# Constants of an attention and FFN layer: one semaphore for each consumer, projection weights in column slices, later loads behind the first tile

### What is the reference?

```python
h = layernorm(x)
q, k, v = h @ Wq + bq, h @ Wk + bk, h @ Wv + bv
q, k = rotary(q), rotary(k)
ctx = softmax(causal(q @ k.T / sqrt(64))) @ v
x = x + layernorm(ctx @ Wo + bo)
# W_real and W_imag (512 x 512) are unfolded from small factors G1, G2
r, i = split(layernorm(x), 2)
f = concat([r @ W_real.T - i @ W_imag.T + bias_real, r @ W_imag.T + i @ W_real.T + bias_imag])
x = x + layernorm(f)
```

### Which lines change?

Each constant gets a semaphore of its own or with what is used beside it, and each consumer waits for that one. The projection weights come in three slices of 512 columns, two DMAs each, and each group of tile 0 waits for its slice. The zero fill of the key tile, the output bias and weights and the FFN bias move on GpSimd behind the first two entries of its list, which make x tile 0 ready for the transpose. `plan()` gets other assumed arrival times.

```diff
--- before.py
+++ after.py
@@ -188,7 +188,7 @@
         if n < NTILES * 27:
             g, r = divmod(n, 27)
             nb, m = divmod(r, 9)
-            if (m or free) and ready(("xtc", g), ("wq",)):
+            if (m or free) and ready(("xtc", g), ("wq", nb)):
                 out.append((g + r / 27.0 + kn["c"] - (0.3 if m else 0), "qkv", (g, nb, m)))
         g = pos["qt"]
         if g < NTILES and free and ready(("rotp", g, 1)):
@@ -237,9 +237,10 @@
         return out
 
     s_pair = [1]
-    done[("wq",)] = 33000.0
+    for nb in range(3):
+        done["wq", nb] = 18000.0 + 8000.0 * nb
     for g in range(min(X_BUFS, NTILES)):
-        done["x", g] = 5000.0 + 1500.0 * g
+        done["x", g] = 5000.0 if g == 0 else 19000.0 + 3000.0 * g
     sp_log = []
     t = 0.0
     events = sorted(done.values())
@@ -377,8 +378,8 @@
     nc = bass.Bass("TRN2", target_bir_lowering=False)
 
     x_d = nc.dram_tensor("x", [NSEQ, T, D], F32, kind="ExternalInput").ap()
-    wqkv_d = nc.dram_tensor("wqkv", [D, 1536], F32, kind="ExternalInput").ap()
-    wo_d = nc.dram_tensor("wo", [D, D], F32, kind="ExternalInput").ap()
+    wqkv_t = nc.dram_tensor("wqkv", [D, 1536], F32, kind="ExternalInput")
+    wo_t = nc.dram_tensor("wo", [D, D], F32, kind="ExternalInput")
     bqkv_t = nc.dram_tensor("bqkv", [1, 1536], F32, kind="ExternalInput")
     bo_t = nc.dram_tensor("bo", [1, D], F32, kind="ExternalInput")
     bffn_t = nc.dram_tensor("bffn", [1, D], F32, kind="ExternalInput")
@@ -473,7 +474,9 @@
             return st.enter_context(nc.semaphore(name))
 
 
-        s_const, s_castc, s_wqkv, s_wo = sem("const_in"), sem("castc_in"), sem("wqkv_in"), sem("wo_in")
+        s_g2, s_tab, s_eye, s_g1, s_wo = sem("g2_in"), sem("tables_in"), sem("eye_in"), sem("g1_in"), sem("wo_in")
+        s_bq, s_bo, s_bf = sem("bqkv_in"), sem("bo_in"), sem("bffn_in")
+        s_wq = [sem(f"wqkv_in{k}") for k in range(3)]
         s_xf = [sem(f"xf_in{k}") for k in range(X_BUFS)]
         s_y = [sem(f"y_out{k}") for k in range(X1_BUFS)]
 
@@ -527,7 +530,7 @@
                         t.wait_ge(e_wg[0], 8)
                         t.wait_ge(e_wg[1], 8)
 
-            t.wait_ge(s_castc, 16 * 5)
+            t.wait_ge(s_g1, 16 * 2)
             for part in range(2):
                 t.wait_ge(v_gl, part + 1)
                 for m in range(4):
@@ -555,7 +558,9 @@
                         if nb == 0:
                             t.wait_ge(v_xt, g + 1)
                             if g == 0:
-                                t.wait_ge(s_wqkv, 16 * 8)
+                                t.wait_ge(s_bq, 16)
+                        if g == 0:
+                            t.wait_ge(s_wq[nb], 16 * 2)
                         wait_bank(ev[:3])
                         t.matmul(o, r128[:], bqkvb[:, nb * 512:(nb + 1) * 512], start=True, stop=False)
                     else:
@@ -580,6 +585,7 @@
                             if g == 0:
                                 t.wait_ge(e_wg[0], 8)
                                 t.wait_ge(e_wg[1], 8)
+                                t.wait_ge(s_bf, 16)
                         wait_bank(ev[:3])
                         t.matmul(o, r128[:], bffnb[:, nb * 512:(nb + 1) * 512], start=True, stop=False)
                     else:
@@ -599,7 +605,7 @@
                     t.wait_ge(g_rot, 3 * (g + 1))
                     t.wait_ge(a_sq, 2 * (g + 1))
                     if g == 0:
-                        t.wait_ge(s_const, 16 * 3)
+                        t.wait_ge(s_eye, 16)
                     wait_bank(ev)
                     for c in range(2):
                         t.transpose(bf16_of(ev, c * 128, (c + 1) * 128),
@@ -621,7 +627,8 @@
                         if nb == 0:
                             t.wait_ge(v_ctxt, g + 1)
                             if g == 0:
-                                t.wait_ge(s_wo, 16 * 8)
+                                t.wait_ge(s_wo, 16 * 2)
+                                t.wait_ge(s_bo, 16)
                         wait_bank(ev[:3])
                         t.matmul(o, r128[:], bob[:, nb * 512:(nb + 1) * 512], start=True, stop=False)
                     else:
@@ -680,7 +687,7 @@
             v.memset(half[:], 0.5).then_inc(v_set, 1)
 
             def weights():
-                v.wait_ge(s_const, 16 * 5)
+                v.wait_ge(s_g2, 16 * 2)
                 for part in range(2):
                     v.tensor_tensor(out=bass.AP(esb, part * 2048, [[E_SLOTS * 1024, 32], [128, 16], [16, 8], [1, 16]]),
                                     in0=bass.AP(g2f, part * 256, [[512, 32], [16, 16], [0, 8], [1, 16]]),
@@ -721,6 +728,8 @@
                     w = 8 if nb < 2 else 4
                     ps, o = home(("qkv", g, nb))
                     v.wait_ge(p_qkv, q + 1)
+                    if q == 0:
+                        v.wait_ge(s_tab, 16 * 2)
                     if q >= 3:
                         v.wait_ge(g_rot, q - 2)
                     src = bass.AP(ps, o, [[2048, 128], [64, w], [2, 32], [1, 2]])
@@ -889,25 +898,29 @@
 
         @block.gpsimd
         def _(p):
-            p.dma_start(out=eyeb[:], in_=eye_d).then_inc(s_castc, 16)
-            p.dma_start(out=g1b[:], in_=g1_d).then_inc(s_castc, 16)
-            p.dma_start(out=bqkvb[:], in_=bass.AP(bqkv_t, 0, [[0, 128], [1, 1536]])).then_inc(s_castc, 16)
-            for c in range(8):
-                p.dma_start(out=wqkv[:, c * 1536:(c + 1) * 1536],
-                            in_=wqkv_d[c * 128:(c + 1) * 128, :]).then_inc(s_wqkv, 16)
-            p.dma_start(out=bob[:], in_=bass.AP(bo_t, 0, [[0, 128], [1, 1024]])).then_inc(s_castc, 16)
-            p.dma_start(out=bffnb[:], in_=bass.AP(bffn_t, 0, [[0, 128], [1, 1024]])).then_inc(s_castc, 16)
+            p.dma_start(out=eyeb[:], in_=eye_d).then_inc(s_g1, 16)
+            p.dma_start(out=g1b[:], in_=g1_d).then_inc(s_g1, 16)
+            p.dma_start(out=bqkvb[:], in_=bass.AP(bqkv_t, 0, [[0, 128], [1, 1536]])).then_inc(s_bq, 16)
+            for nb in range(3):
+                for c in (0, 4):
+                    p.dma_start(out=bass.AP(wqkv, c * 1536 + nb * 512, [[8 * 1536, 128], [1536, 4], [1, 512]]),
+                                in_=bass.AP(wqkv_t, c * 128 * 1536 + nb * 512,
+                                            [[1536, 128], [128 * 1536, 4], [1, 512]])).then_inc(s_wq[nb], 16)
             zero = p.to_reg(0.0)
-            p.memset(ktv[64:128, 0:4:2], 0.0).then_inc(g_set, 1)
-            p.memset(ktv[0:64, 1:4:2], 0.0).then_inc(g_set, 1)
-            p.wait_ge(g_set, 2)
             p.wait_ge(v_set, 5)
             for n_ev, ev in enumerate(order["POOL"]):
                 name, g = ev[0], ev[1]
                 if n_ev == 2:
-                    for c in range(8):
-                        p.dma_start(out=wo[:, c * 1024:(c + 1) * 1024],
-                                    in_=wo_d[c * 128:(c + 1) * 128, :]).then_inc(s_wo, 16)
+                    p.dma_start(out=bob[:], in_=bass.AP(bo_t, 0, [[0, 128], [1, 1024]])).then_inc(s_bo, 16)
+                    for c in (0, 4):
+                        p.dma_start(out=bass.AP(wo, c * 1024, [[8 * 1024, 128], [1024, 4], [1, 1024]]),
+                                    in_=bass.AP(wo_t, c * 128 * 1024,
+                                                [[1024, 128], [128 * 1024, 4], [1, 1024]])).then_inc(s_wo, 16)
+                    p.dma_start(out=bffnb[:], in_=bass.AP(bffn_t, 0, [[0, 128], [1, 1024]])).then_inc(s_bf, 16)
+                    p.wait_ge(g_xb, 1)
+                    p.memset(ktv[64:128, 0:4:2], 0.0).then_inc(g_set, 1)
+                    p.memset(ktv[0:64, 1:4:2], 0.0).then_inc(g_set, 1)
+                    p.wait_ge(g_set, 2)
                 if name == "rs1":
                     p.wait_ge(v_mv1, g + 1)
                     if g:
@@ -1017,11 +1030,11 @@
         @block.sync
         def _(s):
             s.dma_start(out=xf[0][:], in_=x_d[0, 0:128, :]).then_inc(s_xf[0], 16)
-            s.dma_start(out=g2f[:], in_=g2_d).then_inc(s_const, 16)
-            s.dma_start(out=dlt[:], in_=dlt_d).then_inc(s_const, 16)
-            s.dma_start(out=eyef[:], in_=eye_d).then_inc(s_const, 16)
-            s.dma_start(out=cost[:], in_=cos_d).then_inc(s_const, 16)
-            s.dma_start(out=sint[:], in_=sin_d).then_inc(s_const, 16)
+            s.dma_start(out=g2f[:], in_=g2_d).then_inc(s_g2, 16)
+            s.dma_start(out=dlt[:], in_=dlt_d).then_inc(s_g2, 16)
+            s.dma_start(out=cost[:], in_=cos_d).then_inc(s_tab, 16)
+            s.dma_start(out=sint[:], in_=sin_d).then_inc(s_tab, 16)
+            s.dma_start(out=eyef[:], in_=eye_d).then_inc(s_eye, 16)
             for g in range(1, X_BUFS):
                 s.dma_start(out=xf[g][:], in_=x_d[0, g * 128:(g + 1) * 128, :]).then_inc(s_xf[g], 16)
             for what, g in order["SP"]:
```

### What did one profiled run look like?

How to read it: one execution, slowest core, us unless ns; L and a number is a source line. 1 busy time by engine, 2 the same in 40 slices (tenths; PEclk the granted TensorE clock), 3 DMA queues, 4 the chain that set the end, 5 groups by cost and what they waited for, 6 DMA issues and landing times.

```text
span 1072.0 us, 28007 instructions; the slowest of 8 cores (1065.9 to 1072.0 us)
## 1 busy us (share of the span) xinstructions
PE 921.6 (86%) x8609; PEld 494.4 (46%) x8768; DVE 600.1 (56%) x1327; ACT 647.5 (60%) x713; POOL 510.2 (48%) x891
## 2 busy tenths in 40 slices
PE   0169998989899999999999999999899999998882
PEld 0134554445454545554554444555445455554441
DVE  2157877566654465346458788765554555453322
ACT  0104445647577777888872345676667787798850
POOL 9056776455543454344347676635453443332212
PEclk9999999999999999999999999999999999999986
DMA  8910111111110011001001111110110010000000
GB/s 182 156 18 1 61 41 41 41 41 42 40 41 21 21 41 41 21 22 41 22 21 61 61 40 41 41 42 27 55 41 21 22 41 21 22 2 22 21 20 20
DMA packets 12811, 42.22 MB, mean 39 GB/s; under 512 B 1600, under 2 KB 1760, under 8 KB 12672
## 3 DMA queue, kind: packets, MB, share of 16 engines
q1 hardware_dynamic: 9744, 34.22, 8.9%
q0 software_dynamic: 2928, 6.21, 3.8%
HBM read 29.85 MB, written 16.78 MB: 43 GB/s over the span
## 4 chain that ended last, share of the span: by engine, by line
PE 63%; DVE 12%; issue 10%; ACT 6%; POOL 5%; DMA 4%; DVEq 1%; POOLq 0%; ACTq 0%; SPq 0%
PE s_ps L650 16%; PE dn_ps L563 10%; PE dn_ps L668 10%; PE dn_ps L629 9%; PE dn_ps L587 8%; ACT e_s L887 5%; DMA bffnb<-bffn 4%; DVE st L829 1%; PE dn_ps L615 1%; PE dn_ps L560 1%; DVE x1f L763 1%; PE dn_ps L584 1%; DVE x1f L821 1%; PE dn_ps L626 1%; PE dn_ps L572 1%
## 5 line engine op out<-in xcount | busy, mean ns | idle before, releaser
L887 ACT ACTIVATE e_s<-s_ps,cbias 128x1024 bf16<-128x1024 f32 (+1 forms) x576 | 593.3, 1064 | 297.8 <-PE s_ps L650 266.3
L650 PE MATMUL s_ps<-qt_s,kt_s 128*128 128x512 bf16 x998 | 303.3, 378 | 21.7 <-ACT e_s L887 14.6
L668 PEld LDWEIGHTS dn_ps<-v_s,e_s 128*128 128x128 bf16 x4244 | 176.0, 97 | 141.5 <-issue 93.2
L668 PE MATMUL dn_ps<-v_s,e_s 128*128 128x65 bf16 x4244 | 200.8, 193 | 26.1 <-ACT e_s L887 14.1
L563 PE MATMUL dn_ps<-wqkv_s,xt_s 128*128 128x512 bf16 x667 | 190.1, 380 | 1.7 <-issue 0.4
L953 POOL TENSOR_SCALAR_AFFINE_SELECT e_s<-e_s 128x512 bf16<-128x512 bf16 x128 | 82.2, 642 | 168.2 <-ACT e_s L887 167.9
L587 PE MATMUL dn_ps<-wffn_s,x1t 128*128 128x512 bf16 x459 | 135.0, 384 | 0.4
L629 PE MATMUL dn_ps<-wo_s,ctxt 128*128 128x512 bf16 x474 | 132.2, 385 | 2.5 <-DVE ctxt L798 1.5
L946 POOL TENSOR_TENSOR rot<-pa,pb 128x256 bf16<-128x256 f32 (+1 forms) x96 | 70.4, 734 | 109.4 <-DVE pb L734 108.7
L650 PEld LDWEIGHTS s_ps<-qt_s,kt_s 128*128 128x128 bf16 x1088 | 80.0, 97 | 75.9 <-issue 53.9
L563 PEld LDWEIGHTS dn_ps<-wqkv_s,xt_s 128*128 128x128 bf16 x688 | 64.5, 98 | 62.2 <-issue 1.0
(11 more groups left out here) (126 smaller groups left out, 1031.7 us busy)
## 6 DMA issues: line engine op xcount, KB each, us to landing
xf<-x SPq DMA_DIRECT2D x32, 512.0 KB, 3.4
y<-x1f SPq DMA_DIRECT2D x32, 512.0 KB, 2.7
wqkv_s<-wqkv POOLq DMA_DIRECT2D x8, 384.0 KB, 25.4
wo_s<-wo POOLq DMA_DIRECT2D x8, 256.0 KB, 25.2
bqkvb<-bqkv POOLq DMA_DIRECT2D x1, 384.0 KB, 10.0
cos_s<-costab SPq DMA_DIRECT2D x1, 256.0 KB, 9.6
sin_s<-sintab SPq DMA_DIRECT2D x1, 256.0 KB, 15.4
bob<-bo POOLq DMA_DIRECT2D x1, 256.0 KB, 35.5
```

The source lines that it names most:

```text
L650: mm = t.matmul(ps[:, o + 512 * n:o + 512 * n + 512], ktv[:, j, kv_slot(g, blk)], qt[g % QT_BUFS][:, 4 * H * 128:(4 * H + 4) * 128], start ...
L668: mm = t.matmul(ps[:, o + h * 65:o + (h + 1) * 65], esb[:, es + (4 * n + h) * 128:es + (4 * n + h + 1) * 128], vsb[:, at:at + 65], start=( ...
L887: a.activation(out=esb[:, es:es + w], in_=ps[:, o:o + w], func=AF.Exp, scale=0.125, bias=cbias[g % 2][:, 0:1]).then_inc(a_e, 1)
```

### How long did it take before?

| what | value |
| --- | --- |
| median of 3 runs | 1073.76 us (1072.21 to 1167.43) |
| the profiled execution, time | 1073.67 us |
| its span on the slowest core | 1072.0 us |
| TensorE busy (matmul) | 921.6 us, 86% |
| ScalarE, VectorE, GpSimd busy | 647.5, 600.1, 510.2 us |
| TensorE busy, 0 to 27 us | 0.00 us |
| TensorE busy, 27 to 54 us | 4.82 us |
| TensorE busy, 60 to 70 us | 6.13 of 10 us |
| TensorE busy, 80 to 90 us | 9.29 of 10 us |
| TensorE busy, 120 to 300 us | 165.56 of 180 us |
| DMA engines busy, 10 to 30 us; 35 to 45 us | full; 0.70 and 0.64 |

### Did it help?

The edit cost 0.56% of the run time.

| kernel | median us | ratio to before, 95% interval |
| --- | --- | --- |
| before | 1072.52 | |
| changed | 1078.70 | 1.0056 [1.0041, 1.0071] |

The kernel became slower by about half a per cent. Some executions of either kernel ran 9 to 10% longer, one die of them at a lower granted clock; all comparisons leave them out.

The account below looks back on a forecast made before the run. The prediction took TensorE's wait in the head for five casting loads as the limit, with TensorE 92% busy behind it: about 32 us earlier, less 1 to 3 us, so 1073.8 - 30, about 1043 us, range 1033 to 1057.

Parts of the forecast that it names:

- the head waits behind loads that nothing needs yet: Head: TensorE waits for one count of five casting loads; some 27 us are waited out behind loads not yet needed.
- the first projection can start some 30 us earlier: Head: tile 0's projections, first started at 67.6 us, follow their column slices; full-rate work starts about 32 us earlier.
- the forecast 36 to 42: Head: the last column slice of the projection weights should land at 36 to 42 us, as the bytes are the same.
- The FFN build: Head: with a semaphore for each consumer, the FFN weight build waits for 16 KB of factors.
- the output weights would still be there in time: Head: output weights landed by 58 us; their first use moves from 99.0 to about 67 and still finds them.
- full-rate work on TensorE starts at the last slice: Head: full-rate work starts there with 18 of tile 0's 27 matmuls done: 67.6 - 39 + 4, about 32 us earlier.
- VectorE's statistics of the x tiles behind the first: Head: x tile 0, the transposes and VectorE's statistics are done before 30 us.
- less 1 to 3 us for another order of work: Behind the head: the earlier start reaches the end nearly whole, less 1 to 3 us for a changed order of work.
- a TensorE that is 92% busy: Behind the head: TensorE is 92% busy, so an earlier start reaches the end nearly whole.
- a way to a slower kernel: Head: three times the packets, last slice near 60 us, output weights near 80, TensorE stalls at both; 1076 us.

### Why was the prediction wrong?

The main cause of the slower kernel is that the new assumed arrival times made `plan()` write worse instruction lists for all engines (their order, and with it the PSUM banks that TensorE's groups use; which of the two costs the time was not separated). With the new loads and the old lists the kernel took 1045.85 us; the same loads with the new lists took 1078.70; the old loads with the new lists took 1102.67 against 1072.32 before, and with the new loads again, moving only the slices' assumed times by 3 us took 1054.52. So the lists cost 30 to 33 us, and the loads gave 26.5 to 24.

- That the head waits behind loads that nothing needs yet, and that the first projection can start some 30 us earlier, was right. The last slice landed by 39.9 us, inside the forecast 36 to 42. With the old lists the third projection group of tile 0 started at 42.86 us instead of 71.84, and 26.5 us of that 29.0 reached the end; 30 were forecast. The changed kernel itself ran its first projection matmul 39.9 us earlier than before (27.7 against 67.6). The FFN build waits for the 32 KB identity besides the 16 KB of factors, which changes nothing, as it starts at 9.9 us.
- That the output weights would still be there in time was right: landed by 56.6 us, used at 72.4.
- That full-rate work on TensorE starts at the last slice was wrong for the changed kernel by 6 us. Its third group's bias matmul starts at 45.77 us, because TensorE's new list has the transposes of the rotated first tile ahead of it, and they wait for GpSimd until 44.96. VectorE's statistics of the x tiles behind the first, forecast for before 30 us, start only at 32.72, behind its rotary work in the new list.
- The step that failed is "less 1 to 3 us for another order of work". It took the edit of two assumed times in `plan()` for a detail of the head, though `plan()`'s own reckoning of its finish went from 986.7 to 1004.7 us. It was worth 33 us, more than the whole gain. The starts of the output stores in SyncE's timeline show how the lead over the kernel before is lost (tiles counted from 0; lead is against before, in us; each kernel on its slowest core):

| tile | before, us | new loads, old lists (lead) | changed (lead) |
| --- | --- | --- | --- |
| 0 | 129.79 | 100.72 (29.1) | 108.88 (20.9) |
| 1 | 155.47 | 126.28 (29.2) | 125.71 (29.8) |
| 5 | 255.05 | 226.14 (28.9) | 231.99 (23.1) |
| 7 | 310.20 | 281.13 (29.1) | 308.36 (1.8) |
| 8 | 355.60 | 326.94 (28.7) | 330.92 (24.7) |
| 10 | 419.63 | 391.14 (28.5) | 417.77 (1.9) |
| 16 | 611.31 | 582.87 (28.4) | 606.85 (4.5) |
| 19 | 678.99 | 650.19 (28.8) | 691.86 (-12.9) |
| 21 | 749.22 | 720.42 (28.8) | 745.06 (4.2) |
| 25 | 873.28 | 844.59 (28.7) | 879.88 (-6.6) |
| 31 | 1069.14 | 1040.49 (28.6) | 1074.40 (-5.3) |

With the old lists the head start is carried along in each tile (28.1 to 29.2 us), and the spans of the two profiled executions differ by 28.6 us (1072.0 and 1043.4): what the prediction said of a TensorE that is 92% busy holds when the lists stay the same. With the new lists the lead of a single tile jumps up and down by more than 20 us, since these lists also finish single tiles earlier or later beside their neighbours, so no one stretch can be read from it as the place of the loss. Taken together, the changed kernel leads by 14 to 30 us up to tile 6, by at most 9 from tile 9 to tile 17, and is 5 to 7 us behind from tile 24 on.
- The forecast had a way to a slower kernel, late loads behind three times the packets. Its time, 1076 us, lies near the measured one, but the mechanism did not occur: neither the slices (39.9 us) nor the output weights (56.6) landed late, so that the two times are close is luck. The page counts 4,848 packets on the software queue instead of 2,928, and the bytes are the same.

How the 33 us divide can be read only on a core whose trace is complete in both kernels. On core 4, the slowest of the changed kernel, the page has 8,613 matmuls beside 8,768 weight loads, and its TensorE looks idler than it was. Core 7 has all 8,768 in both. There the changed kernel takes 1075.0 us, 950.9 of them with TensorE busy, and new loads with old lists take 1043.4 and 934.3: of 31.6 us, 15.0 are more idle time and 16.6 are longer busy time for the same matmuls. From 100 to 1000 us on core 7, the changed kernel first and then the one with the old lists:

```profile
100.00:1000.00 900.00, 832.56 (x7786) 439.68 (x7783) 513.59 (x1144) 589.25 (x640) 420.87 (x754) 0.99 0.09 33
100.00:1000.00 900.00, 844.71 (x8070) 448.30 (x8069) 522.07 (x1160) 615.42 (x667) 426.36 (x763) 1.00 0.10 34
```

In these 900 us TensorE is idle for about 12 us more. The granted clock takes at most 10.2 us there, on this core as on the slowest, where the kernel with the old lists loses none; a part of that falls into idle time, so how the 16.6 us of longer busy time divide between the clock and the rest is not settled. The waits of TensorE in the changed kernel (who waited, for whom: us, times, longest), core 7, 100 to 1000 us:

```profile
PE s_ps L657 <- ACT e_s L896: 17.5, 32, 1.5
PE dn_ps L675 <- ACT e_s L896: 11.7, 31, 1.0
PE dn_ps L621 <- DVE ctxs L855: 5.7, 5, 1.6
...
PE dn_ps L675 <- DVE x1f L830: 2.1, 5, 1.0
```

and of the one with the old lists:

```profile
PE s_ps L657 <- ACT e_s L896: 14.0, 26, 1.6
PE dn_ps L675 <- ACT e_s L896: 10.9, 30, 0.8
...
PE dn_ps L621 <- DVE ctxs L855: 0.8, 2, 0.4
...
PE dn_ps L675 <- DVE x1f L830: 0.3, 1, 0.3
```

No single wait makes the difference: the two for ScalarE's exponentials grow by 4.3 us, and the two shown for VectorE's `ctxs` and `x1f` by 4.9 and 1.8. That the new lists put work that could fill such gaps in the wrong place is the likely reading and is not shown. Why `plan()`, which picks at each moment the ready job with the lowest priority number, falls into a worse list with these times was not traced further.

### What carries over to other kernels?

When every engine runs a list fixed beforehand, an edit of the scheduler's inputs is a change to the whole kernel, even if it is meant for the first 40 us. Change loads and lists one at a time, look first at the finish that the scheduler itself reckons (here 18.0 us worse, before any chip was used), and try several inputs near the true ones: 3 us in the assumed times of the three slices were worth 24 us. Arrival times nearer to the measured ones do not by themselves make a better list: x tiles 1 to 4 landed at 17.8 to 26.0 us, and the slices by 39.9, and of five pairs of inputs the fastest kernel had the x tiles at 6.5 to 11 us and all slices at 33.

### What was not expected of the hardware?

- Waits of 1 to 1.6 us at TensorE were followed by matmuls at half the clock. In the changed kernel the clock falls at 145 us behind one wait of 1.58 us, a further wait of 1.03 us lies inside the slow stretch, five 512-column matmuls then take 2.34 us (1.24 at full clock), and the stretch of 10 us has a granted clock of 0.77; again at 600 us, behind waits of 1.30 and 1.09 us for ScalarE, 0.83. The kernel before has waits of up to 1.6 us between 120 and 1000 us and no stretch below full clock on the same core, so one such wait alone does not decide it, and what does is open.
- In the head of the changed kernel, five 512-column matmuls in a row take 2.34 us at 38.39 us, as long as the slow ones at 149 us, though the windows there give a granted clock of 1.00. A clock of 1.00 in a stretch that is half idle does not say that its matmuls ran at full speed; their durations do.
- GpSimd's one-column operations stretch under VectorE's build of the factor tile. In the kernel before, the last step of the first `rs1` took 4.40 us beside VectorE's two operations of 4.48 us together; in the changed kernel, behind the build, it took 0.26, and the two steps ahead of it, beside the build, took 1.82 and 2.40 us against 0.23 and 0.57. The Trainium skill, page "SBUF — State Buffer", section "Summary: rules for kernel authors", says that a GpSimd operation is fully blocked by one of VectorE with two SBUF inputs that started first; the trace agrees, as VectorE's operations start at 18.84 us, GpSimd's at 18.97, and they last 4.48 and 4.40 us. It cost nothing here, since in both kernels TensorE was waiting for a load.
